# Routed experts in tiles of 200 slots, with the second product in turned form

## The edit

A tile has 200 slots instead of 128, and its rows are loaded as two pieces of 100, so turning them takes four operations instead of two. The hidden values of one part lie in two banks instead of one; the gate half is made first, with a semaphore of its own. The second product is made in turned form: the second weight is the stationary operand and the 200 activated slots are streamed, in two halves of the output, twelve products a tile instead of six. The second bias is added in that form, from a column that is now loaded together with the first bias (the broadcast load of the second bias is gone). The result is turned back by four operations within the next tile, after its first part, copied by VectorE and stored; after the last tile that is done once more by itself. Slot positions are moved by one tile, so that the first tile of the stored rows is written before any result.

```diff
-SLOT = 128
+SLOT = 200
+PIECE = SLOT // 2
...
+TURN, YTURN = 6, 4
...
-    b1_in, w2_in, b2_in = m.expert_in[1:]
-    eng.dma_start(m.b1[:, u, :], of(d["be1T"]).rearrange("a p n -> (a p) n")).then_inc(b1_in[u], 16)
+    b1_in, w2_in = m.expert_in[1:]
+    eng.dma_start(m.b1[:, u, :], of(d["be12T"]).rearrange("a p n -> (a p) n")).then_inc(b1_in[u], 16)
     eng.dma_start(m.w2[:, u, :, :], of(d["L0_ffn_We2"]).rearrange("a (k p) n -> p (a k) n", p=128)).then_inc(w2_in[u], 16)
-    eng.dma_start(m.b2[:, u, :], of(d["L0_ffn_be2"]).rearrange("a n -> (a n)").partition_broadcast(128)).then_inc(b2_in[u], 16)
...
-                xz = xg_d[0:XROWS * SLOT, :].rearrange("(c p r) n -> c p (r n)", p=SLOT, r=ZR)
-                for c in range(XROWS // ZR):
+                xz = xg_d[SLOT:(XROWS + 1) * SLOT, :].rearrange("(c p r) n -> c p (r n)", p=PIECE, r=ZR)
+                for c in range(2 * XROWS // ZR):
...
-    rows = m.xg_d[j * SLOT:(j + 1) * SLOT, :] if isinstance(j, int) else m.xg_d[bass.ds(j * SLOT, SLOT), :]
-    eng.dma_start(m.xg[:], rows).then_inc(m.rows_in, 16)
+    rows = m.xg_d[(j + 1) * SLOT:(j + 2) * SLOT, :] if isinstance(j, int) else m.xg_d[bass.ds(j * SLOT + SLOT, SLOT), :]
+    eng.dma_start(m.xg[:], rows.rearrange("(a p) n -> p a n", p=PIECE)).then_inc(m.rows_in, 16)
 
 
 def turn_slots(pe, m, j):
     pe.wait_ge(m.rows_in, 16 * j + 16)
     above(pe, m.turned_copied, j)
     for k in range(KD):
-        mm = pe.transpose(m.bank[3][:, k * SLOT:(k + 1) * SLOT], m.xg[:, k * 128:(k + 1) * 128], m.ident)
+        for a in range(2):
+            mm = pe.transpose(m.bank[TURN][:, k * SLOT + a * PIECE:k * SLOT + (a + 1) * PIECE], m.xg[:, a, k * 128:(k + 1) * 128],
+                              m.ident[:PIECE, :PIECE])
     mm.then_inc(m.turned, 1)
 
 
 
 
     act.wait_ge(m.turned, j + 1)
-    act.activation(m.xgT[:], m.bank[3][:, 0:KD * SLOT].rearrange("p (k n) -> p k n", k=KD), ACT.Copy).then_inc(m.turned_copied, 1)
+    act.activation(m.xgT[:], m.bank[TURN][:, 0:KD * SLOT].rearrange("p (k n) -> p k n", k=KD), ACT.Copy).then_inc(m.turned_copied, 1)
     load_slots(act, m, j + 1)
 
 
 
         C = HM // 2
         gel, act_e = sb("gel_e", [128, C, 2, SLOT]), sb("act_e", [128, HM, SLOT])
-        y, none = sb("y_rows", [128, D]), sb("no_rows", [128, D])
-
-        h_done, gelu_done, act_done, y_done, y_copied, y_out = (sem("e" + n) for n in
-            ("h_done", "gelu_done", "act_done", "y_done", "y_copied", "y_out"))
+        yT, y, none = sb("y_turned", [128, KD, SLOT]), sb("y_rows", [PIECE, 2, D]), sb("no_rows", [PIECE, 2 * D])
+
+        g_done, h_done, gelu_done, act_done, y_done, y_copied, y_out = (sem("e" + n) for n in
+            ("g_done", "h_done", "gelu_done", "act_done", "y_done", "y_copied", "y_out"))
+        yT_copied, y_turned = sem("eyT_copied"), sem("ey_turned")
         none_done, none_out = sem("none_done"), sem("none_out")
-        w1_in, b1_in, w2_in, b2_in = m.expert_in
+        w1_in, b1_in, w2_in = m.expert_in
         m.y_out = y_out
 
 
                     with eng.Fori(bounds[u], bounds[u + 1]) as j:
                         tile(j, u)
                     if more and after is not None:
-                        after(i, u)
+                        after(i, u, bounds[u + 1])
 
             with eng.Fori(0, E0 // 2 - 1) as i:
                 pair(i, True)
                 load_context(sp, d, m, 3, 1)
 
                 def store(j, u):
-                    hold(sp, y_copied, j + 2, m.passed)
-                    sp.dma_start(m.y_d[bass.ds(j * SLOT, SLOT), :], y[:]).then_inc(y_out, 16)
-
-
-                experts(sp, lambda i, u: None, store, lambda i, u: load_expert_rest(sp, d, m, 2 * i + u + 2, u))
+                    hold(sp, y_copied, j + 1, m.passed)
+                    sp.dma_start(m.y_d[bass.ds(j * SLOT, SLOT), :].rearrange("(a p) n -> p a n", p=PIECE), y[:]).then_inc(y_out, 16)
+
+
+                def rest(i, u, end):
+
+                    hold(sp, yT_copied, end + 1, m.passed)
+                    load_expert_rest(sp, d, m, 2 * i + u + 2, u)
+                experts(sp, lambda i, u: None, store, rest)
+                end = sp.value_load(m.first_tile[0:1, E0:E0 + 1], min_val=1, max_val=ET)
+                store(end, 0)
 
             @block.gpsimd
             def _(pool):
                 m.clear_spent(pool)
 
+                pool.memset(yT[:], 0.0).then_inc(yT_copied, 1)
                 pool.memset(none[:], 0.0).then_inc(none_done, 1)
                 pool.wait_ge(none_done, 1)
                 for t in range(B):
                     pool.tensor_tensor(m.x[:, t, :], m.ys[:, t, :], m.x[:, t, :], ALU.add).then_inc(m.shared_added, 1)
                 end = pool.value_load(m.first_tile[0:1, E0:E0 + 1], min_val=1, max_val=ET)
                 with pool.Fori(end, ET + 1) as j:
-                    pool.dma_start(m.y_d[bass.ds(j * SLOT, SLOT), :], none[:]).then_inc(none_out, 16)
+                    pool.dma_start(m.y_d[bass.ds(j * SLOT + SLOT, SLOT), :].rearrange("(p a) n -> p (a n)", p=PIECE), none[:]).then_inc(none_out, 16)
                 for b in range(2):
                     pool.wait_ge(m.keys_out[b], 16)
                     for c in range(4):
             def _(act):
                 def gelus(j, u):
                     for c in range(C):
-                        act.wait_ge(h_done, C * j + c + 1)
+                        act.wait_ge(g_done, C * j + c + 1)
                         act.wait_ge(act_done, C * j + c + 1)
                         for i in range(2):
-                            ins = act.activation(gel[:, c, i, :], m.bank[c][:, (2 + i) * SLOT:(3 + i) * SLOT], ACT.Gelu,
+                            ins = act.activation(gel[:, c, i, :], m.bank[2 * c + 1][:, i * SLOT:(i + 1) * SLOT], ACT.Gelu,
                                                  bias=m.b1[:, u, HM + 2 * c + i:HM + 2 * c + i + 1])
                         ins.then_inc(gelu_done, 1)
                     copy_turned_slots(act, m, j + 1)
 
                 experts(act, lambda i, u: hold(act, b1_in[u], 16 * i + 16, m.passed), gelus,
-                        lambda i, u: load_expert_first(act, d, m, 2 * i + u + 2, u))
+                        lambda i, u, end: load_expert_first(act, d, m, 2 * i + u + 2, u))
                 end = act.value_load(m.first_tile[0:1, E0:E0 + 1], min_val=1, max_val=ET)
                 hold(act, m.rows_in, 16 * end + 32, m.passed)
 
             @block.vector
             def _(dve):
                 dve.sem_inc(act_done, C)
-                dve.sem_inc(y_copied, 1)
+
+                def rows(j):
+
+                    dve.wait_ge(y_turned, j + 1)
+                    dve.wait_ge(y_out, 16 * j + 16)
+                    dve.tensor_copy(y[:], m.bank[YTURN][:PIECE, 0:2 * D].rearrange("p (a n) -> p a n", a=2)).then_inc(y_copied, 1)
 
                 def multiply(j, u):
+                    rows(j)
                     for c in range(C):
                         dve.wait_ge(gelu_done, C * j + c + 1)
+                        dve.wait_ge(h_done, C * j + c + 1)
                         dve.wait_ge(y_done, j + 1)
                         for i in range(2):
-                            ins = dve.scalar_tensor_tensor(out=act_e[:, 2 * c + i, :], in0=m.bank[c][:, i * SLOT:(i + 1) * SLOT],
+                            ins = dve.scalar_tensor_tensor(out=act_e[:, 2 * c + i, :], in0=m.bank[2 * c][:, i * SLOT:(i + 1) * SLOT],
                                                            scalar=m.b1[:, u, 2 * c + i:2 * c + i + 1], in1=gel[:, c, i, :],
                                                            op0=ALU.add, op1=ALU.mult)
                         ins.then_inc(act_done, 1)
                     dve.wait_ge(y_done, j + 2)
-                    dve.wait_ge(y_out, 16 * j + 16)
-                    dve.tensor_tensor(y[:], m.bank[4][:, 0:D], m.b2[:, u, :], ALU.add).then_inc(y_copied, 1)
+                    dve.tensor_tensor(yT[:], m.bank[7][:, 0:KD * SLOT].rearrange("p (k n) -> p k n", k=KD),
+                                      spread_over(m.b1[:, u, 2 * HM:2 * HM + KD], 2, SLOT), ALU.add).then_inc(yT_copied, 1)
 
                 def biases(i, u):
-                    dve.wait_ge(b1_in[u], 16 * i + 16)
-                    hold(dve, b2_in[u], 16 * i + 16, m.passed)
+                    hold(dve, b1_in[u], 16 * i + 16, m.passed)
                 experts(dve, biases, multiply)
+                rows(dve.value_load(m.first_tile[0:1, E0:E0 + 1], min_val=1, max_val=ET))
 
             @block.tensor
             def _(pe):
                 pe.sem_inc(y_done, 1)
+
+                def turn_back(j):
+
+                    pe.wait_ge(yT_copied, j + 1)
+                    for o in range(KD):
+                        for a in range(2):
+                            mm = pe.transpose(m.bank[YTURN][:PIECE, a * D + o * 128:a * D + (o + 1) * 128], yT[:, o, a * PIECE:(a + 1) * PIECE],
+                                              m.ident)
+                    mm.then_inc(y_turned, 1)
 
```

(52 more changed lines are left out.)

## What the kernel has to compute

```python
logits = (xf @ Wr + br) / TAU
top_val, top_idx = top_k(logits, 2)
top_w = softmax(top_val)
w = einsum('nke,nk->ne', one_hot(top_idx, E), top_w)
h = einsum('nd,edh->enh', xf, We1) + be1[:, None, :]      # (12, 896, 1536)
a, g = split(h, 2)
act = a * gelu(g)                                          # (12, 896, 768)
yE = einsum('enh,ehd->end', act, We2) + be2[:, None, :]    # (12, 896, 256)
yr = einsum('end,ne->nd', yE, w)
return (ys + yr)                                           # ys: the shared expert
```

## Where the time went without the edit

| what | value |
|---|---|
| median of three runs | 677.3 us (674.35 to 678.48) |
| profiled execution, its own time | 672.67 us |
| its span in the trace | 671.0 us |
| TensorE matmul busy | 615.4 us, 92% |
| TensorE weight load busy | 486.2 us, 72% |
| VectorE busy | 387.4 us, 58% |
| ScalarE busy | 314.8 us, 47% |
| GpSimd busy | 144.9 us, 22% |
| first products of the experts (L1061) | 1008 records, 116.7 us busy |
| second products of the experts (L1069) | 252 records, 57.9 us busy |

### Profiler output for the unedited kernel

The page is one execution under the profiler, slowest core; times in us unless marked ns, Lnnn a source line. Parts: engine busy times, 40 slices in busy tenths (PEclk is TensorE's granted clock), DMA queues, the critical chain, the costliest instruction groups (busy, mean ns, idle before and its releaser), DMA issues. The chain is left out here.

```text
span 671.0 us, 14213 instructions
## 1 busy us (share of the span) xinstructions
PE 615.4 (92%) x4611; PEld 486.2 (72%) x4612; DVE 387.4 (58%) x1087; ACT 314.8 (47%) x864; POOL 144.9 (22%) x159
## 2 busy tenths in 40 slices
PE   3899989998999899999999989989999997898997
PEld 1466666776647799999999987668888885535675
DVE  3368887887342222222222225658988875498666
ACT  1676666663410222222222224379999983474100
POOL 2263333302053720000000007610000120092000
PEclk9999999999799999999999999989999997899899
DMA  7262222024932299768655508766898900300000
GB/s 218 54 192 68 78 65 57 23 71 164 380 121 71 62 268 255 226 204 279 230 180 180 181 31 245 232 171 128 168 170 150 184 5 1 143 2 0 15 21 22
DMA packets 63628, 89.16 MB, mean 133 GB/s; under 512 B 18889, under 2 KB 56058, under 8 KB 63322
## 3 DMA queue, kind: packets, MB, share of 16 engines
q1 hardware_dynamic: 51576, 56.95, 31.2%
q10 hardware_dynamic: 8194, 20.79, 9.8%
q0 software_dynamic: 3808, 10.78, 5.7%
HBM read 67.49 MB, written 17.94 MB: 127 GB/s over the span
## 5 line engine op out<-in xcount | busy, mean ns | idle before, releaser
L1061 PEld LDWEIGHTS bank<-xgT,w 128*128 128x128 f32 x1008 | 115.2, 192 | 9.6 <-issue 8.9
L1061 PE MATMUL bank<-xgT,w 128*128 128x128 f32 x1008 | 116.7, 276 | 5.7 <-issue 5.6
L1017 ACT ACTIVATE gel_e<-bank,b 128x128 f32<-128x128 f32 x126 | 39.3, 363 | 137.2 <-PE bank L1061 137.2
L1037 DVE SCALAR_TENSOR_TENSOR act_e<-bank,b,gel_e 128x128 f32<-128x128 f32 x126 | 38.4, 346 | 96.1 <-ACT gel_e L1017 96.1
L1300 ACT ACTIVATE ys<-xn,least 112x375 f32<-112x375 f32 x128 | 76.6, 601 | 1.4 <-DVE least L1382 0.8
L1382 DVE CUSTOM_DVE_ANT_0 xn<-bank,bias 112x375 f32<-112x375 f32 x128 | 65.6, 545 | 12.4 <-PE bank L1509 11.3
L540 DVE TENSOR_TENSOR attn<-attn,keep 125x448 f32<-125x448 f32 x96 | 64.1, 727 | 11.3 <-ACT attn L510 11.0
L1516 PE MATMUL bank<-const,ys 112*125 112x112 f32 x384 | 62.8, 273 | 0.3 <-issue 0.3
L1516 PEld LDWEIGHTS bank<-const,ys 112*125 112x125 f32 x384 | 60.6, 192 | 1.9 <-issue 0.9
L510 ACT ACTIVATE attn<-bank 125x448 f32<-125x448 f32 x96 | 45.2, 545 | 28.6 <-PE bank L638 28.4
L1069 PE MATMUL bank<-w,act_e 128*128 128x256 f32 x252 | 57.9, 379 | 0.0
(11 more groups left out here) (255 smaller groups left out, 1007.9 us busy)
## 6 DMA issues: line engine op xcount, KB each, us to landing
w<-in_L_ffn_We ACTq DMA_DIRECT2D x10, 1536.0 KB, 7.8
w<-in_L_ffn_We SPq DMA_DIRECT2D x12, 768.0 KB, 7.1
ks<-keys SPq DMA_DIRECT2D x24, 375.0 KB, 6.6
ctxT<-in_ctxT SPq DMA_DIRECT2D x16, 375.0 KB, 3.8
keys<-halves SPq DMA_DIRECT2D x8, 750.0 KB, 6.3
xg<-zeros SPq DMA_DIRECT2D x7, 512.0 KB, 5.7
qd<-queries SPq DMA_DIRECT2D x60, 56.0 KB, 7.2
w<-in_L_ffn_We SPq DMA_DIRECT2D x2, 1536.0 KB, 8.1
```

The costliest lines, as they stand in the source:

```text
L1017: ins = act.activation(gel[:, c, i, :], m.bank[c][:, (2 + i) * SLOT:(3 + i) * SLOT], ACT.Gelu, bias=m.b1[:, u, HM + 2 * c + i:HM + 2 * c + ...
L1037: ins = dve.scalar_tensor_tensor(out=act_e[:, 2 * c + i, :], in0=m.bank[c][:, i * SLOT:(i + 1) * SLOT], scalar=m.b1[:, u, 2 * c + i:2 * c ...
L1061: mm = pe.matmul(m.bank[c][:, i * SLOT:(i + 1) * SLOT], m.w1[:, u, k, part * 128:(part + 1) * 128], m.xgT[:, k, :], start=k == 0, stop=k = ...
```

## Expected

TensorE was taken to bound the expert stage, falling from about 182 to 165 us: 17 us saved, less about 2 us behind the last tile, leaves 15 us. Predicted 662 us, range 656 to 677.

## Measured

Run time went down by 1.1%.

| | before | after |
|---|---|---|
| median of the runs | 677.89 us (674.35 to 680.12) | 668.15 us (665.72 to 669.68) |
| ratio | | 0.9887 (95%: 0.985 to 0.9925) |
| profiled execution | 672.67 us | 669.68 us |
| first product of the experts, records and busy | 1008, 116.7 us | 576, 105.8 us |
| second product of the experts | 252, 57.9 us | 288, 51.0 us |

The medians differ by 9.7 us, 1.4%; the ratio of the runs, 0.9887, makes it 1.1%, with an interval from 0.75 to 1.5%. 15.3 us, 2.3%, were forecast.

A forecast was written before the change was run, and what follows sets the result against it.

The forecast's parts named there:

- the number of tiles and the price of one: Expert stage: 12 tiles likeliest instead of 21, each 13.1 us, or 13.8 with the change of expert.
- the tail: Behind the last tile: turned add, four turnings and a copy before the store the gather awaits, about 2 us more.
- the transfers finish inside that time: Expert stage before: ScalarE, VectorE and transfers finish within TensorE's 8.27 us a tile, 8.95 us where the expert changes.
- the price of a change of expert: Between experts' tiles: the next tile starts after 8.95 us instead of 8.27; 12 such tiles counted before.
- the forecast of 15 us: Whole kernel: 17 us saved in the expert stage, about 2 us more behind the last tile, leaving 15 us saved.

## Afterwards

### Why the prediction was wrong

**The main cause.** The time fell because 12 tiles of 12.99 us replace 21 tiles of 8.17 to 8.95 us. It fell by 9.7 us, and not by the 18.1 us that the same kernel gains without its zero stores into spare tiles, because these stores, grown from six of 128 KB to nine of 200 KB, hold up the second weight of the third expert. That load landed 16.3 us after issue, where 11.3 us were left; TensorE stood for 5.3 us and then lost 2.7 us at the lower clock. With these stores taken out and nothing else changed in the work, the load landed in 9.3 us, the wait was gone, and the kernel took 658.9 us, 0.9745 of the kernel before, against 668.35 us with them, measured beside it.

A rival way out was not tried. TensorE stood because the kernel waits for both weights in front of an expert's first product. The first weight was there at 248.7 us; the second is first used 8.9 us into a tile (276.06 to 284.97 in the next one), here at about 264 us by that estimate, and it landed at 259.9. So a wait placed in front of the second product might have hidden the late load with the stores left in.

**Right: the number of tiles and the price of one.** The forecast took 12 tiles as likeliest, 171 ns for a record of 200 columns, 0.1 us for a turning and 13.1 us for a tile. The trace shows 12 tiles, (284.62 - 279.21) / 32 = 169 ns, 0.79 us for all eight turnings, and 12.99 us. With the new form but tiles of 128 slots the kernel took 687.19 us, 1.0153 of before, so the gain comes from the 2,400 slots computed instead of 2,688. The form alone costs time: a tile of 128 slots took 8.47 us in it, against 8.17 before, and a new wait of 4.07 us came on top.

**Right: the tail.** About 2 us more were forecast between the last product and the first gather; it was 5.83 - 3.28 = 2.55 us.

**Wrong: that "the transfers finish inside that time".** This step of the forecast was read from the tiles of before, where an expert whose load is on its way mostly has two tiles of others in front of it. At the third expert the load of the second weight took 13.1 us already in the kernel before (transfers issued from 240 to 241.2 us), of about 14 that it had:

```profile
w<-in_L_ffn_We SPq DMA_DIRECT2D x1, 768.0 KB, 13.1
```

The change cut that time to 11.3 us, since each of the first two experts now has a single tile, and raised the fill from 0.79 to 1.84 MB (9 x 204,800 bytes) at the same moment. Each half was seen by itself: with the larger fill put into the kernel before, the load took 16.7 us, the wait was 3.46 us and the time 1.0043 of before; with the shorter time and no fill there was no wait. The new tiles with the old, smaller fill were not run; a load of 13.1 us as before would still be 1.8 us late there, by estimate. In 128 pieces instead of 100 the same bytes gave 0.9828 and 0.9879 in two runs, with waits of 0.56 and 6.30 us, so the wait doesn't need the 100 pieces. The bytes don't settle it alone either: in the run with 0.56 us the third expert's first weight was issued 2.97 us ahead of the first zero store, in the three traces with a wait of over 5 us 1.26 to 1.37 us ahead. Whether that head start decides stays open. The Trainium skill says in "DMA: Bandwidth & Descriptors", section "Issuing engines are not separate DMA queues", that transfers from all issuing engines run on the same 16 DMA engines and interleave; the trace agrees: three engines had issued the traffic, and the transfer engines were busy throughout the wait (share 1.04 to 1.07).

**Wrong in size: the price of a change of expert.** The forecast took 8.27 us for a tile inside an expert and 0.68 us for a change, each from one instance, and charged the change 12 times on both sides, 182 us for the stage before and 165 after. In the timeline of the kernel before, a change can cost nothing: the tile at 238.29 is a new expert's and follows after 8.17 us, the one at 255.39 after 8.93.

```profile
230.12 5.52 PE L1061 MATMUL bank<-xgT,w 128*128 128x128 f32 x48
238.29 5.52 PE L1061 MATMUL bank<-xgT,w 128*128 128x128 f32 x48
246.46 5.52 PE L1061 MATMUL bank<-xgT,w 128*128 128x128 f32 x48
255.39 5.62 PE L1061 MATMUL bank<-xgT,w 128*128 128x128 f32 x48 [0.60 <-issue]
```

Six gaps show in the stage before, 2.95 us in all, for eleven changes; 21 tiles at 8.27 us and these gaps make 176.6 us, and the stage was 176.8 us. After, where the weights were in time, a change costs nothing, so 12 x 12.99 = 155.9 us were possible: 20.9 us saved in the stage and 18.4 behind the tail. The kernel without the fill measured 18.1 us less than before. Of the 20.9 us the wait and the lower clock behind it took 8.0 and a slow start of the first tile 1.8, which leaves 11.1; the stage as measured was 10.8 us shorter. So the forecast of 15 us was too small for the mechanism and too large for the kernel as it is. That 668.15 us still lies in the forecast range of 656 to 677 is partly luck: the price of a change, set too high, hid a part of the wait that was left out.

**Open.** The first tile's first 16 records took 4.5 to 4.65 us instead of 2.9 in four of the five traces with 200 slots, at the lower clock (0.50 from 229 to 231 us in the changed kernel) after 2.7 us without products. The kernel before has the same gap without the loss, and so has the fifth trace, that of the quickest run in 128 pieces; why was not tried.

### What to carry to other kernels

When tiles become fewer and larger, count again how long each load has, in tiles, at the place where it is shortest: here at the third expert, where other traffic starts too. Work that grows with the tile size without serving any result, like the fill of spare tiles, should be sized again, or moved away from a load that the next tile waits for. A wait that stands in front of work which doesn't use what it waits for is worth moving back; no run tried that here. And a price that is multiplied by the number of tiles should be read from several instances: the 0.68 us for a change, taken from one, was 0.27 us of idle time on average (2.95 / 11).

### What the hardware showed that was not expected

Transfers of 100 rows left transfer engines idle. The zero fill of the row buffer went at 397 GB/s in 128 rows of 4 KB in the kernel before (165 to 177 us, together with weight loads issued in that window) and at 231 GB/s in 100 rows of 4 KB after (168 to 185 us, with one such load):

```profile
DMA packets 1870, 4.76 MB, mean 397 GB/s; under 512 B 153, under 2 KB 929, under 8 KB 1869
```

```profile
DMA packets 1464, 3.93 MB, mean 231 GB/s; under 512 B 101, under 2 KB 642, under 8 KB 1463
```

The busy share of the transfer engines was 0.63 from 176 to 180 us in the kernel after. The Trainium skill, "DMA: Bandwidth & Descriptors", section "Why a DMA increments its semaphore by 16 and not by 1", states that such a copy takes the largest number of engines up to 16 that divides the outer dimensions of both sides, 10 for 100 partitions; the trace agrees, since 10 / 16 = 0.625. Here nothing waited for that fill. For some direct copies issued by GpSimd the Trainium skill, in the same section, has 100 partitions on 15 engines. No run here shows that: the spare stores, issued by GpSimd, landed in 7.2 us in 100 pieces and in 6.5 and 7.4 us in the two runs with 128.

The wait also cost twice: after 5.3 us without products the clock was granted at 0.50, and 16 records took 5.54 us instead of 2.87, half as much again as the wait itself. After the wait of 0.56 us the same 16 records took 2.97 us.
